# A gated attention block on one core: all query and key projections ahead of round 0's maxima, and round 1's stack sent from ScalarE's queue

## The chip, the core and the metric
The kernel runs on one core of a Trainium2 chip. Five engines work side by side and are joined by semaphores: TensorE (PE in the rows), VectorE (DVE), ScalarE (ACT), GpSimd (POOL) and SyncE (SP). SP and ACT each have a queue from which they send DMA transfers, and the core's sixteen DMA engines serve both queues. The time is that of the device in microseconds, from one execution of the whole program; smaller is better.

## The reference
Four batches of 512 tokens with 256 features pass through a gated cross attention of another kind and then through a block with two attention modules ("mixture of attentions") and a mixture of experts. The change lies in the attention modules, of which this is the core:

```
q = einsum('btd,mdhk->mbhtk', n1, mha_wq) + mha_bq      # M = 2 modules, 16 heads, 16 columns each
kk = einsum('btd,mdhk->mbhtk', n1, mha_wk) + mha_bk
v = einsum('btd,mdhk->mbhtk', n1, mha_wv) + mha_bv
scores = einsum('mbhtk,mbhsk->mbhts', q, kk) / sqrt(16)
attn = softmax(scores, axis=-1)
ctx = einsum('mbhts,mbhsk->mbthk', attn, v)
mha_probs = softmax(mean(n1, axis=1) @ mha_rw + mha_rb)  # the routing over the two modules
```

All data are float32.

## The kernel before
Every engine runs a program of its own, written by hand in the order in which it is to work; nothing is scheduled by a tool. `batch_row` is written once for each engine and runs for the four batches; the parts of one batch that the change touches lie in its middle.

**Projections.** `project_qk(n)`, n = 0 to 7, makes one block of 128 columns of the query (even n) or key (odd n), 128 x 512, in a bank of PSUM. Each passes through `high_part(n)` on ACT (line 627), which writes a rounded value to `q_hi` or into `k_parts`, and then through `low_part(n)` on DVE (line 903), which writes what the rounding lost. `qk_hi` and `qk_lo` count these. Block j = n // 2 holds heads 8j to 8j + 7, sixteen partitions each. `values(t)`, t = 0 to 3, makes the value product of 128 tokens, and `copy_values(t)` (ACT, line 631) moves it to `V`.

**Stacks.** The heads are treated in HT = 8 rounds; round r takes head r of each of the four blocks. A matmul needs its operands at fixed partitions, so four DMA transfers per round (line 408) copy sixteen partitions of `q_hi`, `q_lo` and `k_parts`, each to 32 partitions of `QS` and `KS`. `RING` = 4 slots hold four rounds. Round 0 is sent in pieces, by tiles (blocks j): tiles 0 and 1 as soon as four low parts are made, tile 2 after six, tile 3 after eight; `stacked_early` and `stacked` count the landings. SP sends all of them, in order.

**Maxima and scores.** The time of a batch is counted in steps of two products each, eight steps per round. `score_for_max` (line 1183) makes scores in banks 0 to 2, from which DVE takes the maxima of the rows (`maxima`, line 913); these run `LEAD` = 12 steps ahead of `score` (line 1192), whose result ACT exponentiates (line 672). In the text, step m is the m-th step of the maxima. When a round has all its maxima, DVE splits them (lines 941 and 942), PE transposes them (line 1262), DVE copies the result to `max_rows` (line 932), and ACT sends it by DMA into two more rows of `QS` (line 650). The first `score` of a round waits for that transfer (`max_stacked`). `value_product` (line 1216) multiplies the exponentials with `V`.

**The routing.** At step m = `ROUTE_STEP` = 5 PE multiplies the sum over the tokens with the router's weights, two steps later DVE mixes two biases with the result (lines 949 to 952).

## Time and profile before

| | |
|---|---|
| Median of 3 runs | 1089.21 us (1087.63 to 1090.51) |
| The profiled execution | 1088.56 us, of which the span of instructions is 1086.8 us |
| PE busy | 942.5 us (87%) |
| DVE busy | 647.8 us (60%) |
| ACT busy | 416.1 us (38%) |
| Mean granted clock of TensorE | 0.931 of full |

The time of the profiled execution is the span and 1.8 us around it. Rows name an engine, a line of the kernel and what it writes and reads (`KS<-k_parts`); "idle before" in brackets is the time for which the engine stood still, and the arrow says what ended it.

### The profile page before, as it was taken

How to read it: one execution, taken by the hardware profiler on the slowest of the kernel's cores; microseconds unless marked ns; L12 is line 12 of the kernel's file. 1: busy time of each engine (PE TensorE's matmuls, PEld its weight loads, DVE VectorE, ACT ScalarE, POOL GpSimd, SP SyncE). 2: the span in 40 equal slices, each digit the busy share in tenths (PEclk: the TensorE clock that was granted, in tenths of full speed). 3: DMA queues.
4: the chain of work that ended last, by engine and by line, in shares of the span. 5: the costliest groups of instructions: out<-in, count | busy, mean ns of one | idle time of the engine just before them, and what ended most of it. 6: DMA issues, size and time to landing. Idle time of an engine off the chain costs nothing.

```text
span 1086.8 us, 11890 instructions
## 1 busy us (share of the span) xinstructions
PE 942.5 (87%) x3889; PEld 530.2 (49%) x3889; DVE 647.8 (60%) x1281; ACT 416.1 (38%) x789; POOL 113.6 (10%) x96
## 2 busy tenths in 40 slices
PE   5894859999999868999999985999999985999957
PEld 2453335545566435544656533544555642555435
DVE  4756458883834567885462655888373445888231
ACT  2010217765221216766221222766422121676521
POOL 6013000000221200000220300000022200000000
PEclk9987969999999978999999996999999987899969
DMA  8000297812200277740220048780220028782020
GB/s 290 12 0 1 34 113 78 87 45 78 78 1 1 39 89 88 80 80 4 77 78 1 19 52 105 81 100 20 78 78 1 0 39 100 82 85 30 2 77 20
DMA packets 32805, 62.99 MB, mean 58 GB/s; under 512 B 4798, under 2 KB 24036, under 8 KB 29156
## 3 DMA queue, kind: packets, MB, share of 16 engines
q1 hardware_dynamic: 31136, 61.63, 35.5%
q8 instruction: 34, 0.56, 0.2%
q10 hardware_dynamic: 1412, 0.53, 0.2%
q14 instruction: 31, 0.25, 0.1%
q0 software_dynamic: 192, 0.01, 0.0%
HBM read 25.99 MB, written 2.10 MB: 26 GB/s over the span
## 4 chain that ended last, share of the span: by engine, by line
PE 50%; issue 27%; DMA 8%; DVE 6%; POOL 4%; SPq 2%; ACT 2%; POOLq 0%; DVEq 0%; ACTq 0%
PE PS L1032 21%; PE PS L1183 9%; PE PS L1216 8%; PE PS L1192 8%; DMA KS<-k_parts 4%; DMA QS<-max_rows 3%; SPq L408 2%; POOL rstd L483 2%; PE PS L1290 1%; DVE nat L762 1%; DVE neg_max L913 1%; DMA WO<-in_L_xattn_wo 1%; PE PS L1271 1%; DVE stats L741 1%; ACT PROB L672 1%
## 5 line engine op out<-in xcount | busy, mean ns | idle before, releaser
L913 DVE TENSOR_REDUCE neg_max<-PS 128x1 f32<-128x512 f32 x512 | 324.1, 682 | 101.1 <-PE PS L1183 97.8
L672 ACT ACTIVATE PROB<-PS 128x512 f32<-128x512 f32 x512 | 270.9, 601 | 178.8 <-PE PS L1192 177.7
L1183 PE MATMUL PS<-KS,QS 96*128 96x512 f32 x384 | 181.7, 497 | 65.9 <-DMA KS<-k_parts 46.7
L1183 PEld LDWEIGHTS PS<-KS,QS 96*128 96x128 f32 x384 | 80.0, 211 | 159.7 <-DVE neg_max L913 66.2
L1192 PE MATMUL PS<-QS,KS 98*128 98x512 f32 x384 | 156.9, 415 | 0.8 <-ACT PROB L672 0.8
L1216 PE MATMUL PS<-PROB,V 128*17 128x512 f32 x1024 | 133.9, 598 | 4.3 <-DMA QS<-max_rows 4.3
L483 POOL TENSOR_TENSOR rstd<-var_eps,minus_half 128x2 f32<-128x2 f32 (+1 forms) x40 | 33.5, 838 | 753.3 <-DVE var_eps L751 753.3
L1192 PEld LDWEIGHTS PS<-QS,KS 98*128 98x128 f32 x384 | 75.7, 199 | 20.6 <-ACT PROB L672 8.8
L565 ACT ACTIVATE geluT<-PS 128x512 f32<-128x512 f32 x32 | 19.1, 597 | 128.8 <-PE PS L1032 128.8
L1032 PE MATMUL PS<-W,hT 128*128 128x256 f32 x256 | 56.2, 380 | 3.7 <-DVE hT L863 3.7
L1032 PE MATMUL PS<-actT,W 128*128 128x512 f32 x128 | 58.3, 616 | 1.1 <-ACT actT L602 1.1
L1183 PE MATMUL PS<-KS_lent,QS_lent 96*128 96x512 f32 x128 | 55.2, 432 | 0.0
L1032 PEld LDWEIGHTS PS<-W,hT 128*128 128x128 f32 x256 | 48.3, 190 | 13.3 <-issue 6.9
L1192 PE MATMUL PS<-QS_lent,KS_lent 98*128 98x512 f32 x128 | 50.5, 435 | 2.4 <-ACT PROB L672 2.4
L825 DVE SCALAR_TENSOR_TENSOR X<-PS,out_w,X 128x512 f32<-128x512 f32 x16 | 12.0, 748 | 58.6 <-PE PS L1032 58.6
L1216 PEld LDWEIGHTS PS<-PROB,V 128*17 128x17 f32 x1024 | 17.4, 95 | 52.7 <-ACT PROB L672 20.9
L1032 PEld LDWEIGHTS PS<-actT,W 128*128 128x128 f32 x128 | 25.2, 198 | 32.0 <-issue 30.4
L602 ACT ACTIVATE actT<-PS,COLS 128x256 f32<-128x256 f32 x32 | 16.9, 560 | 62.0 <-PE PS L1075 61.9
L1183 PEld LDWEIGHTS PS<-KS_lent,QS_lent 96*128 96x128 f32 x128 | 24.2, 189 | 31.8 <-DVE neg_max L913 27.2
L1075 PE MATMUL PS<-ident,nat 128*128 128x128 f32 x96 | 16.4, 303 | 25.8 <-DVE nat L762 25.6
L1032 PE MATMUL PS<-n2T,EW1a 128*128 128x512 f32 x64 | 31.6, 644 | 6.2 <-DMA EW1a<-in_L_ffn_fw 6.2
L1032 PE MATMUL PS<-actT,MWK 128*128 128x512 f32 x64 | 37.0, 708 | 0.0
(155 smaller groups left out, 1151.8 us busy)
## 6 DMA issues: line engine op xcount, KB each, us to landing
KS<-k_parts SPq DMA_DIRECT2D x40, 256.0 KB, 8.8
W<-in_L_xattn_w SPq DMA_DIRECT2D x8, 1024.0 KB, 7.5
QS<-q_hi SPq DMA_DIRECT2D x20, 256.0 KB, 4.6
QS<-q_lo SPq DMA_DIRECT2D x20, 256.0 KB, 8.6
KS_lent<-k_parts SPq DMA_DIRECT2D x16, 256.0 KB, 8.4
x_in<-in_x SPq DMA_DIRECT2D x4, 512.0 KB, 3.7
emb<-in_ctx SPq DMA_DIRECT2D x4, 512.0 KB, 7.9
QS_lent<-q_hi SPq DMA_DIRECT2D x8, 256.0 KB, 6.5
```

The source lines that it names most:

```text
L408: sp.dma_start(dst.bitcast(F32), src.bitcast(F32)).then_inc(done.sem, 16)
L483: nc.gpsimd.tensor_tensor(rstd[:, h, 0:w], var_eps[:, h, 0:w], minus_half[:, 0:w], ALU.pow).then_inc(done.sem, 1)
L565: act.activation(geluT[:, i, :], PS[:, 6 + i % 2, :], ACT.Gelu).then_inc(gelu_made.sem, 1)
L602: a = act.activation(dst[:, i, h * HW:(h + 1) * HW], PS[:, bank + h, i * HW:(i + 1) * HW], ACT.Identity, scale=col(scale, i), bias=col(bia ...
L672: act.activation(PROB[:, blk % 2, s % NJ, half, :], PS[:, SCORE_BANK + u % SCORE_BANKS, :], ACT.Exp, scale=KD ** -0.5).then_inc(exped.sem, 1)
L825: nc.vector.scalar_tensor_tensor(X12[:, rows, :], PS[:, 6 + i, :].rearrange("p (a d) -> p a d", a=2), out_w[:, e:e + 1], X12[:, rows, :], ...
L913: nc.vector.tensor_reduce(neg_max[:, g % 2, c:c + 1], PS[:, n % MAX_BANKS, :], AX.X, ALU.max, negate=True).then_inc(max_red.sem, 1)
L1032: a = pe.matmul(dst, lhs(k), rhs(k), start=(k == 0), stop=(k == n - 1))
L1075: a = pe.transpose(PS[:, bank + h, at0:at0 + P], src[:, t, k * P:(k + 1) * P], ident[:, :])
L1183: pe.matmul(PS[:, n % MAX_BANKS, :], QS[slot][0:ROW_MAX, j, t * P:(t + 1) * P], KS[slot][0:ROW_MAX, j, :], start=True, stop=True).then_inc ...
L1192: pe.matmul(PS[:, SCORE_BANK + u % SCORE_BANKS, :], KS[slot][0:ROWS, j, st * P:(st + 1) * P], QS[slot][0:ROWS, j, :], start=True, stop=Tru ...
L1216: a = pe.matmul(PS[QUAD * j:QUAD * j + KD + 1, 6, :], V[:, st, HT * j + blk // 2, :], PROB[:, blk % 2, j, half, :], start=(st == 0), stop= ...
```

## The change
Four things are changed.

1. The eight projections stand in one piece ahead of all maxima, in banks 2 to 7, 3 and 4, and with them their high and low parts. The four value products go in among round 0's maxima, behind steps 1, 3, 4 and 6, and so does the routing product, which moves from bank 7 to bank 5.
2. Round 0's stack is sent in two halves (tiles 0 and 1, tiles 2 and 3) instead of a half and two quarters.
3. Round 1's stack is sent by ACT, when all parts are made, instead of by SP. `stack_round` becomes a function that takes the queue.
4. The transpose of a round's maxima stays behind the next round's first step, except for round 0's, which moves ahead of round 1's first maxima (`turn_max(1)`).

```diff
-EARLY_TILES = (slice(0, 2), slice(2, 3))
-EARLY = 4
+EARLY_TILES = (slice(0, 2), slice(2, 4))
+VALUE_STEPS = (1, 3, 4, 6)
 ROUTE_STEP = 5
+ROUTE_BANK = 5
+QK_BANKS = (2, 3, 4, 5, 6, 7, 3, 4)
...
+        def stack_round(eng, r, tiles, done):
+
+            n = (KD, 2, (tiles.stop - tiles.start) * T)
+            k = k_parts[KD * r:KD * r + KD, :, tiles, :].rearrange("p a j t -> p a (j t)")
+            for block, q_part in enumerate((q_hi, q_lo)):
+                q = q_part[KD * r:KD * r + KD, tiles, :].rearrange("p (a j) t -> p a (j t)", a=1).broadcast_to(n)
+                for dst, src in ((QS, q), (KS, k)):
+                    at0 = ROW_PARTS + 2 * KD * block
+                    dst = dst[r % RING][at0:at0 + 2 * KD, tiles, :].rearrange("p j t -> p (j t)")
+                    eng.dma_start(dst.bitcast(F32), src.bitcast(F32)).then_inc(done.sem, 16)
...
                 for tiles, done in zip(EARLY_TILES, stacked_early):
                     sp.wait_ge(qk_lo.sem, qk_lo.at(b, 2 * tiles.stop))
                     sp.wait_ge(qk_hi.sem, qk_hi.at(b, 2 * tiles.stop))
-                    stack_round(0, tiles, done)
-                sp.wait_ge(qk_lo.sem, qk_lo.at(b, 2 * NJ))
-                sp.wait_ge(qk_hi.sem, qk_hi.at(b, 2 * NJ))
-                stack_round(0, slice(EARLY_TILES[-1].stop, NJ))
-                for r in range(1, RING):
-                    stack_round(r)
+                    stack_round(sp, 0, tiles, done)
+                for r in range(2, RING):
+                    stack_round(sp, r, slice(0, NJ), stacked[r])
                 for r in range(RING, HT):
 
                     sp.wait_ge(scored.sem, scored.at(b, 2 * PER_ROUND * (r + 1 - RING)))
-                    stack_round(r)
+                    stack_round(sp, r, slice(0, NJ), stacked[r % RING])
...
-                for n in range(NJ):
+                for n in range(2 * NJ):
                     high_part(n)
-                for t in range(2):
-                    copy_values(t)
-                for n in range(NJ, 2 * NJ):
-                    high_part(n)
-                for t in range(2, NT):
+                act.wait_ge(qk_hi.sem, qk_hi.at(b, 2 * NJ))
+                act.wait_ge(qk_lo.sem, qk_lo.at(b, 2 * NJ))
+                stack_round(act, 1, slice(0, NJ), stacked[1])
+                for t in range(NT):
                     copy_values(t)
...
-                for n in range(NJ):
+                for n in range(2 * NJ):
                     low_part(n)
-                dve.wait_ge(mv_done.sem, mv_done.at(b, 1))
-                nc.vector.memset(V[:, :, :, KD:KD + 1], 1.0).then_inc(v_ones.sem, 1)
-                for m in range(EARLY):
-                    low_part(NJ + m)
-                    maxima(m)
-
-                for s in range(EARLY - LEAD, LAST_STEP + 1):
+
+                for s in range(-LEAD, LAST_STEP + 1):
...
-                for n in range(NJ):
+                for n in range(2 * NJ):
+                    if n == NJ and before is not None:
+                        pe.wait_ge(eo_added.sem, eo_added.at(before, 2 * TOP))
                     project_qk(n)
-                if before is not None:
-                    pe.wait_ge(eo_added.sem, eo_added.at(before, 2 * TOP))
 
                 def values(t):
 
                     if t >= 2:
                         pe.wait_ge(mv_copied.sem, mv_copied.at(b, t - 1))
+                    else:
+                        pe.wait_ge(qk_lo.sem, qk_lo.at(b, 5 + t))
                     product(PS[:, 6 + t % 2, :], lambda k: actT[:, k, t * P:(t + 1) * P],
                             lambda k: MWV[:, k, :, :].rearrange("p m d -> p (m d)"), ND).then_inc(mv_done.sem, 1)
-
-                for t in range(2):
-                    values(t)
 
...
-                    if u >= SCORE_BANKS:
+                    if u < SCORE_BANKS:
+                        pe.wait_ge(qk_lo.sem, qk_lo.at(b, 2 * NJ))
+                        if SCORE_BANK + u == ROUTE_BANK:
+                            pe.wait_ge(logits_made.sem, logits_made.at(b, 1))
+                    else:
...
-                for m in range(EARLY):
-                    project_qk(NJ + m)
-                    if m == 0:
-                        pe.wait_ge(stacked_early[0].sem, stacked_early[0].at(b, 4 * 16))
-                    for half in range(2):
-                        score_for_max(m, half)
-                for t in range(2, NT):
-                    values(t)
+                def turn_max(g):
+
+                    pe.wait_ge(max_split.sem, max_split.at(b, g))
+                    if g == 1:
+                        pe.wait_ge(mv_copied.sem, mv_copied.at(b, NT))
+                    if g >= 4:
+                        pe.wait_ge(cn_made.sem, cn_made.at(b, g - 3))
+                    pe.transpose(PS[0:2 * NT * NJ, 7, 0:P], max_parts[:, (g - 1) % 2, :], ident[:, :]).then_inc(max_turned.sem, 1)
...
-                        pe.wait_ge(stacked_early[1].sem, stacked_early[1].at(b, 4 * 16))
-                    if m < STEPS and i == (0 if g else 2 * EARLY_TILES[1].stop):
-                        pe.wait_ge(stacked[g % RING].sem, stacked[g % RING].at(b, 4 * 16 * (g // RING + 1)))
+                    for tiles, done in zip(EARLY_TILES, stacked_early):
+                        if m == 2 * tiles.start:
+                            pe.wait_ge(done.sem, done.at(b, 4 * 16))
+                    if m == PER_ROUND:
+                        turn_max(1)
+                    if PER_ROUND <= m < STEPS and i == 0:
+                        pe.wait_ge(stacked[g % RING].sem, stacked[g % RING].at(b, 4 * 16 * len(range(g % RING or RING, g + 1, RING))))
...
+                    if m in VALUE_STEPS:
+                        values(VALUE_STEPS.index(m))
                     if m == ROUTE_STEP:
 
-                        pe.wait_ge(mv_copied.sem, mv_copied.at(b, NT))
                         pe.wait_ge(sum_wide_made.sem, sum_wide_made.at(b, 1))
-                        product(PS[:, 7, 0:M], lambda k: sum_wide[:, k, :], lambda k: RW[:, k, :], ND).then_inc(route_done.sem, 1)
-                    if i == 0 and 1 <= g <= HT:
-
-                        pe.wait_ge(max_split.sem, max_split.at(b, g))
-                        if g == 1:
-                            pe.wait_ge(logits_made.sem, logits_made.at(b, 1))
-                        if r >= 2:
-                            pe.wait_ge(cn_made.sem, cn_made.at(b, r - 1))
-                        pe.transpose(PS[0:2 * NT * NJ, 7, 0:P], max_parts[:, (g - 1) % 2, :], ident[:, :]).then_inc(max_turned.sem, 1)
+                        product(PS[:, ROUTE_BANK, 0:M], lambda k: sum_wide[:, k, :], lambda k: RW[:, k, :], ND).then_inc(route_done.sem, 1)
+                    if i == 0 and 2 <= g <= HT:
+                        turn_max(g)
```

The rows of the programs show the order. On PE, from the value products of batch 0 on, before (`MWQ` and `MWK` are the weights of query and key, `MWV` those of values; `KS,QS` is a product for maxima):

```order
L1032 MATMUL PS<-MWV,actT 128x512 x4
L1032 MATMUL PS<-actT,MWQ 128x512 [waits qk_lo]
L1032 MATMUL PS<-actT,MWQ 128x512
L1183 MATMUL PS<-KS,QS 128x512 [waits stacked_early0]
L1183 MATMUL PS<-KS,QS 128x512
L1032 MATMUL PS<-actT,MWK 128x512 [waits qk_lo]
L1032 MATMUL PS<-actT,MWK 128x512
L1183 MATMUL PS<-KS,QS 128x512
L1183 MATMUL PS<-KS,QS 128x512 [waits max_red]
L1032 MATMUL PS<-actT,MWQ 128x512 [waits qk_lo]
L1032 MATMUL PS<-actT,MWQ 128x512
L1183 MATMUL PS<-KS,QS 128x512 [waits max_red] x2
```

The same place after the change, from the fifth projection on:

```order
L1022 MATMUL PS<-actT,MWQ 128x512 x2
L1022 MATMUL PS<-actT,MWK 128x512 x2
L1022 MATMUL PS<-actT,MWQ 128x512 [waits qk_lo]
L1022 MATMUL PS<-actT,MWQ 128x512
L1022 MATMUL PS<-actT,MWK 128x512 [waits qk_lo]
L1022 MATMUL PS<-actT,MWK 128x512
L1172 MATMUL PS<-KS,QS 128x512 [waits stacked_early0]
L1172 MATMUL PS<-KS,QS 128x512 x2
L1172 MATMUL PS<-KS,QS 128x512 [waits max_red]
L1022 MATMUL PS<-MWV,actT 128x512 [waits qk_lo]
L1022 MATMUL PS<-MWV,actT 128x512
L1172 MATMUL PS<-KS,QS 128x512 [waits max_red] x4
```

Projections 4 to 7 have moved ahead of the wait for `stacked_early0`; the value products that stood there now stand among the maxima, the first behind step 1. Further on, where steps 4 to 7 lie, before:

```order
L1032 MATMUL PS<-MWV,actT 128x512 [waits mv_copied]
L1032 MATMUL PS<-MWV,actT 128x512
L1032 MATMUL PS<-MWV,actT 128x512 [waits mv_copied]
L1032 MATMUL PS<-MWV,actT 128x512
L1183 MATMUL PS<-KS,QS 128x512 [waits max_red,stacked_early1]
L1183 MATMUL PS<-KS,QS 128x512 [waits max_red] x3
L1032 MATMUL PS<-RW,sum_wide 128x2 [waits sum_wide_made,mv_copied]
L1032 MATMUL PS<-RW,sum_wide 128x2
L1183 MATMUL PS<-KS,QS 128x512 [waits max_red,stacked0]
L1183 MATMUL PS<-KS,QS 128x512 [waits max_red] x3
L1183 MATMUL PS<-KS,QS 128x512 [waits max_red,stacked1]
L1183 MATMUL PS<-KS,QS 128x512 [waits max_red]
```

And after:

```order
L1172 MATMUL PS<-KS,QS 128x512 [waits max_red,stacked_early1]
L1172 MATMUL PS<-KS,QS 128x512 [waits max_red]
L1022 MATMUL PS<-MWV,actT 128x512 [waits mv_copied]
L1022 MATMUL PS<-MWV,actT 128x512
L1172 MATMUL PS<-KS,QS 128x512 [waits max_red] x2
L1022 MATMUL PS<-RW,sum_wide 128x2 [waits sum_wide_made]
L1022 MATMUL PS<-RW,sum_wide 128x2
L1172 MATMUL PS<-KS,QS 128x512 [waits max_red] x2
L1022 MATMUL PS<-MWV,actT 128x512 [waits mv_copied]
L1022 MATMUL PS<-MWV,actT 128x512
L1172 MATMUL PS<-KS,QS 128x512 [waits max_red] x2
L1195 MATMUL PS<-ident,max_parts 32x128 [waits mv_copied,max_split]
```

Values 2 and 3 stood ahead of the wait for `stacked_early1` and now stand behind it, and there is no wait for `stacked0` any more. SP's queue behind its first four transfers of batch 0, before (the last number is the elements per row, 512 for each tile):

```order
L408 DMA QS<-q_hi 32x1x512 [waits qk_hi,qk_lo]
L408 DMA KS<-k_parts 32x1x512
L408 DMA QS<-q_lo 32x1x512
L408 DMA KS<-k_parts 32x1x512
L408 DMA QS<-q_hi 32x1x512 [waits qk_hi,qk_lo]
L408 DMA KS<-k_parts 32x1x512
L408 DMA QS<-q_lo 32x1x512
L408 DMA KS<-k_parts 32x1x512
L408 DMA QS<-q_hi 32x1x2048
L408 DMA KS<-k_parts 32x1x2048
L408 DMA QS<-q_lo 32x1x2048
L408 DMA KS<-k_parts 32x1x2048
```

And SP's queue after the change, at the same place:

```order
L362 DMA QS<-q_hi 32x1x1024 [waits qk_hi,qk_lo]
L362 DMA KS<-k_parts 32x1x1024
L362 DMA QS<-q_lo 32x1x1024
L362 DMA KS<-k_parts 32x1x1024
L362 DMA QS<-q_hi 32x1x2048
L362 DMA KS<-k_parts 32x1x2048
L362 DMA QS<-q_lo 32x1x2048
L362 DMA KS<-k_parts 32x1x2048
```

ACT's program after the change, from the last high parts (line 619) over its new transfers to the copies of values:

```order
L619 ACTIVATE q_hi<-PS,COLS 128x512 [waits qk_done]
L619 ACTIVATE k_parts<-PS,COLS 128x512 [waits qk_done]
L362 DMA QS<-q_hi 32x1x2048 [waits qk_lo,qk_hi]
L362 DMA KS<-k_parts 32x1x2048
L362 DMA QS<-q_lo 32x1x2048
L362 DMA KS<-k_parts 32x1x2048
L623 ACTIVATE V<-PS 128x32x16 [waits mv_done] x4
L634 ACTIVATE mprob,small<-logits,small 128x2 [waits logits_made]
L641 DMA QS<-max_rows 2x16x128 [waits max_copied]
```

SP's first large transfers are now round 2's; round 1's stand in ACT's program between the last high part and the copies of values.

## Rows read from the trace of the kernel before

**Rows 1.** The list of waits (us, times, longest), and line L650's own.
```profile
PE PS L1183 <- DMA KS<-k_parts: 46.7, 8, 8.4
...
  PE PS L1183: 17.0, 4
```

**Rows 2.** Busy time by stretches of batch 0, with clock and DMA.
```profile
core 0: us, PE busy (x) PEld busy (x) DVE busy (x) ACT busy (x) POOL busy (x), PEclk, DMA share, GB/s
...
135.16:147.96 12.80, 3.95 (x14) 2.00 (x12) 6.58 (x16) 0.99 (x3) 2.34 (x1) 0.73 0.98 116
147.96:157.17 9.21, 4.95 (x9) 2.42 (x10) 5.06 (x9) 0.00 (x0) 0.00 (x0) 0.50 0.90 111
```

**Rows 3.** The chain of work of 104 to 170 us: start, duration, what.
```profile
116.33 0.72 SPq L408
...
123.31 0.73 PE PS L1183 x2
...
132.58 0.76 DVE k_parts L903
...
137.14 1.75 SPq L408
...
147.96 0.81 PE PS L1183
...
150.08 0.20 DVE max_rows L932
...
150.30 6.82 DMA QS<-max_rows
...
157.17 0.80 PE PS L1183
```

**Rows 4.** The timeline of batch 0: start, duration, engine, line, operation.
```profile
112.91 1.88 PE L1032 MATMUL PS<-actT,MWK 128*128 128x512 f32 x4
...
114.62 3.60 PE L1032 MATMUL PS<-MWV,actT 128*128 128x512 f32 x8
...
118.06 1.88 PE L1032 MATMUL PS<-actT,MWQ 128*128 128x512 f32 x4
...
120.69 0.75 DVE L903 SCALAR_TENSOR_TENSOR q_lo<-PS,COLS,q_hi 128x512 fp32r<-128x512 f32 x1 [3.84 <-ACT q_hi L627]
...
123.85 1.29 DVE L913 TENSOR_REDUCE neg_max<-PS 128x1 f32<-128x512 f32 x2 [2.40 <-PE PS L1183]
...
123.88 3.42 PE L1032 MATMUL PS<-actT,MWK 128*128 128x512 f32 x4
...
141.46 0.15 DVE L949 RECIPROCAL small<-small 128x1 f32<-128x1 f32 x1
...
142.30 0.48 DVE L952 SCALAR_TENSOR_TENSOR mix_bo<-mbo_row,mprob,mix_bo 128x256 f32<-128x256 f32 x1
```

**Rows 5.** Three stretches of 2 us: DMA share and GB/s stand last.
```profile
120.00:122.00 2.00, 0.00 (x0) 0.00 (x0) 0.75 (x1) 0.66 (x1) 0.00 (x0) 1.00 0.99 102
...
146.00:148.00 2.00, 0.04 (x1) 0.04 (x1) 0.00 (x0) 0.00 (x0) 0.00 (x0) 0.50 1.20 176
156.00:158.00 2.00, 0.83 (x2) 0.73 (x3) 0.00 (x0) 0.00 (x0) 0.00 (x0) 0.50 0.77 169
```

**Rows 6.** Stretches by the clock: the granted clock is the third number from the end.
```profile
124.00:127.50 3.50, 3.50 (x6) 1.43 (x5) 1.14 (x2) 0.17 (x1) 0.00 (x0) 0.51 0.00 0
127.50:131.00 3.50, 3.50 (x11) 1.89 (x10) 2.56 (x4) 1.21 (x2) 0.00 (x0) 1.00 0.19 30
141.20:161.60 20.40, 9.38 (x19) 5.88 (x20) 9.45 (x20) 2.39 (x4) 2.34 (x1) 0.50 0.95 112
```

**Rows 7.** DMA issues of 104 to 172 us: KB each, median us to landing.
```profile
KS<-k_parts SPq DMA_DIRECT2D x6, 256.0 KB, 8.9
...
KS<-k_parts SPq DMA_DIRECT2D x2, 128.0 KB, 4.4
...
KS<-k_parts SPq DMA_DIRECT2D x4, 64.0 KB, 2.3
```

More of the change, by code:

```diff
@@ L302, in build @@
         v_ones = count("v_ones", 1)
-        stacked = [count(f"stacked{s}", 4 * 16 * len(range(s, HT, RING))) for s in range(RING)]
+        stacked = [count(f"stacked{s}", 4 * 16 * len(range(s or RING, HT, RING))) for s in range(RING)]
         stacked_early = [count(f"stacked_early{i}", 4 * 16) for i in range(len(EARLY_TILES))]
@@ L395, in stack_rounds @@
             def stack_rounds(b, after):
-                def stack_round(r, tiles=slice(0, NJ), done=None):
-                    s = r % RING
-                    done = done or stacked[s]
-                    n = (KD, 2, (tiles.stop - tiles.start) * T)
-                    k = k_parts[KD * r:KD * r + KD, :, tiles, :].rearrange("p a j t -> p a (j t)")
-                    for block, q_part in enumerate((q_hi, q_lo)):
-                        q = q_part[KD * r:KD * r + KD, tiles, :].rearrange("p (a j) t -> p a (j t)", a=1).broadcast_to(n)
-                        for dst, src in ((QS, q), (KS, k)):
-                            at0 = ROW_PARTS + 2 * KD * block
-                            dst = dst[s][at0:at0 + 2 * KD, tiles, :].rearrange("p j t -> p (j t)")
-                            sp.dma_start(dst.bitcast(F32), src.bitcast(F32)).then_inc(done.sem, 16)
                 for tiles, done in zip(EARLY_TILES, stacked_early):
@@ L1152, in project_qk @@
                     m, half = j // (NJ // M), j % (NJ // M)
-                    if n >= NJ:
-                        last = max(k for k in range(n) if qk_bank(k) == qk_bank(n))
+                    if QK_BANKS.index(QK_BANKS[n]) < n:
+                        last = max(k for k in range(n) if QK_BANKS[k] == QK_BANKS[n])
                         pe.wait_ge(qk_lo.sem, qk_lo.at(b, last + 1))
-                    product(PS[:, qk_bank(n), :], lambda k: w[:, m, k, half * P:(half + 1) * P], lambda k: actT[:, k, :],
+                    product(PS[:, QK_BANKS[n], :], lambda k: w[:, m, k, half * P:(half + 1) * P], lambda k: actT[:, k, :],
                             ND).then_inc(qk_done.sem, 1)
@@ L1219, in value_product @@
                         a.then_inc(pv_done.sem, 1)
-                for s in range(EARLY - LEAD, LAST_STEP):
+                for s in range(-LEAD, LAST_STEP):
                     m, r = s + LEAD, s // PER_ROUND
```

13 lines of the change are left out of this document (7 added, 6 removed).

## Prediction

> **What bounds the kernel now.** I read the page first: TensorE is busy 942.5 of 1086.8 us (the table above), so what can be won is its idle time. The list of waits then says where that lies in this part of the program: TensorE waits eight times, 46.7 us together, for a stack transfer (`KS<-k_parts`), and four times, 17.0 us, for the row of maxima (`QS<-max_rows`) [rows 1]. That is three waits in each of the four batches, 63.7 us in all, and nothing outside them is touched by the change. The table by stretches of batch 0 shows them: of the 12.80 us from 135.16 TensorE works 3.95, of the next 9.21 us 4.95, and the clock is down at 0.50 of full (1.2 of 2.4 GHz) in the second [rows 2]. The other batches repeat it: 46.7 us in eight waits are 11.7 a batch, of which the one before round 1's first maxima takes up to 8.4 [rows 1].
>
> The chain of work gives the order of events in batch 0 [rows 3]. The fourth low part ends, SP sends the first half of round 0's stack at 116.33, it lands at 123.31. The last low part ends at 133.34 (132.58 + 0.76), then come round 0's last quarter and round 1's stack on the same queue, and round 1 has landed at 147.96: 14.6 us after its last input. Two maxima later VectorE copies the row of maxima (150.08), ACT sends it at 150.30, and scoring begins at 157.17. Everything after that moves as one block with this start, so the sum is: by how much does the copy at 150.08 move, and does the 6.9 us behind it (150.30 to 157.17) stay.
>
> **All eight projections first.** TensorE's work is the same, product for product. Now values 0 and 1 stand at 114.62 and project 4 starts at 118.06 [rows 4]; a product takes 1.72 us at full clock (118.06 - 114.62, two products, halved). After the change the fifth projection stands at 114.62, the eighth at 114.62 + 3 x 1.72 = 119.78. Its banks (3 and 4, read for the last time by low parts 1 and 2) are free by then. From the start of a projection to the end of its low part takes 121.44 - 118.06 = 3.38 us [rows 4], so the last low part ends at 123.16, against 133.34: the inputs of all stacks are ready 10.2 us sooner. In later batches the wait for `eo_added` moves ahead of projection 4; the store that waits for the same event goes out long before it, so it costs nothing.
>
> **First half of the maxima.** The four steps m = 0 to 3 start with the landing at 123.31 as before. TensorE has stood still for 1.8 us then (121.5 to 123.3) instead of 3.4; now, behind 3.4 us of rest, the clock is granted at 0.51 from 124 to 127.5 and a product takes 3.42 us [rows 4, 6]. Eight reductions need 8 x 0.64 = 5.1 us [rows 4]; values 0 and 1 among them leave VectorE without input for some 0.5 us each. They are done at about 129.4. This covers the two products that moved in; without that cover they would cost 3.4 us.
>
> **The second half of round 0 and round 1, now together.** At 123.2 SP issues tiles 2 and 3 of round 0 (four of 128 KB, 0.52 MB) and at the same moment ACT issues round 1 (four of 256 KB, 1.05 MB) [rows 7]. The wait of step m = 4 is for the first of these; call its landing E. Alone the same half stack took 123.31 - 116.33 = 7.0 us [rows 3]: 5.1 us at the 102 GB/s of the row [rows 5] and 1.9 us besides. So:
> - if the two streams don't hinder each other, E = 123.2 + 7.0 = 130.2;
> - if all 1.57 MB share the one rate at which a lone stream goes, 105 GB/s (102 in the row, rounded up since starts and ends overlap), and the pieces alternate (small of the one, large of the other, as many of each), both end together: 15.0 + 1.9, E = 140.1.
>
> Which? The queue never shows two stacks on two queues. But where one round's tail and the next round's head fly together, which read other partitions (16 rows each), the rate is 176 and 169 GB/s over 2 us, against 102 in the half stack's middle [rows 5]. So most of the limit sits with the sixteen source rows, not with the engines. I take 150 GB/s, nearer to these than to the lone stream since they hold slow flanks, with pieces that alternate: 1.57 MB in 10.5 us, + 1.9: E = 135.6.
>
> The Trainium skill ("SBUF — State Buffer", Door 1: The DMA port swizzle) states the same limit: sixteen partitions reach four ports, about 109 GB/s; the trace agrees with 102. It puts partitions 0 to 15 and 16 to 31 on different ports, and by an estimate from it alone both streams could reach 218 GB/s together, which would make E 132.3, the place of the second rival below. No row here shows that rate.
>
> **From E to the copy.** Four steps with values 2, values 3 and the routing product among them. At full clock: 0.54 until the first reduction, eight reductions 5.1, a gap of 0.75 in front of step 5 (step 4's pair on TensorE 0.45, values 2 1.72, then 0.4 to the first result: 2.6, while VectorE is free at 1.82) and in the same way 0.9 in front of step 7, routing's shift 0.3, the split of the maxima 0.5, the mixing of biases 1.3 (141.46 to 142.78), step 8's pair 1.3: 10.7 us [rows 4]. Before, values 2 and 3 lay ahead of step 4 and the mixing lay under the wait for round 1; both lose that cover here. The transpose of the maxima moves ahead of step 8's wait, which costs nothing but gains nothing either, since VectorE still copies behind step 8's reductions. With the clock at half each product takes 3.42 [rows 4]: step 5's maxima begin 4.8 us behind E instead of 2.6, step 7's 10.5 instead of about 6.4, and the whole takes 15.0. TensorE rests from 129.4 to 135.6; it fell behind rests of 3.4 and 8.3 us, so it falls here too. Behind the shorter rest it came back after 3.5 us of work, behind the longer one it stayed down for 20.4 us, in which TensorE was busy for 9.38 [rows 6]. I take 12.5 us, between the ends: copy at 148.1. Round 1 has landed with E, so its own wait is gone.
>
> **Behind the copy.** Scoring waits for ACT's small transfer, 6.9 us while SP's rounds fill the engines [rows 3]. Rounds 2 and 3 (2.1 MB at 105, 20 us) now run from 135.6 to 155.6, and the copy's transfer would land at 155.2: still beside them, so 6.9 stays. Bounds: 2.3 us if the engines are free, as the 64 KB pieces landed [rows 7]; 8 us if round 3 queues up more.
> ACT's four issues take about 0.7 us each, and 1.75 where a queue is full [rows 3]; so ACT is free by 130 at the latest. Behind them stand the copies of values 0 and 1, for which only values 2 and 3 wait, behind E: hidden.
>
> **Sum.** 150.1 - 148.1 = 2.0 us a batch, 8 us in four. The profiled execution took 1088.56 us (span 1086.8), so 1080.6; the median of the runs is 0.65 above it: 1081.
>
> **The rivals.**
> - *No contention* (0.15): E = 130.2, rest under 1 us, full clock, copy at 140.9, 9.2 us a batch: 1052. For it: the rates of 169 and 176. Against it: every engine serves both queues, and these rates lasted 2 us.
> - *Bytes shared equally* (0.17): the half stack is through when both streams have moved 0.52 MB: 1.05 MB at 150, + 1.9, E = 132.1. Rest 2.7 us, about 11 us to the copy, 143.1: 7 us a batch, 1061.
> - *Slower* (0.20): ACT's stream takes turns with the half stack that everybody waits for. Its price is the place of E; it decides from E = 150.1 - 12.5 = 137.6 on, that is, when the two move less than 1.57 MB in 12.5 us, 126 GB/s. At 105 GB/s E is 140.1, the copy stands at 152.6 to 155.1, 2.5 to 5 us a batch later: 1099 to 1109. For it: one 16 KB transfer beside SP's stream took 6.9 us, so queues do hold each other up. The Trainium skill speaks for it too ("DMA: Bandwidth & Descriptors", Issuing engines are not separate DMA queues): a second issuing engine saves issue time only. By that rule the time is this rival's; the trace has nothing with two large streams to test it.
> - *Given back* (0.08): the gain at the copy is real, but the small transfer waits longer behind rounds 2 and 3 (8 to 9 us): within 3 us of before.
> - My forecast holds 0.40, with its own range of 1074 to 1091 by the clock's two ends (E + 10.7 to E + 15.0).
>
> **Chances.** What this kernel's measurement can tell from no change is about 0.3%, 3.3 us. Faster: 0.15 + 0.17 + 0.33 of my case = 0.65. The same: 0.07 of my case and 0.08 = 0.15. Slower: 0.20. The range leaves out most of the no-contention case and the worst of the slow one: 1058 to 1098.
>
> **What the profile after should show.** The last low part ends about 18 us after the first projection starts in batch 0 (was 28). The wait of step 8 for `KS<-k_parts` (8.4) is gone, and a wait of about 6 us stands before step 4 in its place: four of them. A combined rate over 105 GB/s for some 10 us behind the second issue confirms the rate; a half stack that lands 12.4 us behind its issue confirms the alternation, 7 or 17 refutes it. The granted clock at 0.50 in the four steps behind it shows the price of the rest. What would make me wrong: E before 133 (I forecast too little), or beyond 138 (wrong sign), or a transfer of the row of maxima that no longer takes 6.9 us.

## The result: more than twice the gain that was forecast
The changed kernel takes 1071.02 us (median of 4, 1070.55 to 1074.27) against 1088.74 us (4 runs beside it, 1087.63 to 1090.51): a ratio of 0.985, 95% interval 0.982 to 0.987. That is 1.5% faster, clear of the spread of the runs and in the direction of the forecast: by 17.7 us, where 8 were expected. The profiled execution took 1074.27 us (span 1072.5, mean granted clock 0.943), the slowest of the four; its span is 14.3 us shorter than the one before. TensorE is as busy as it was, 941.9 us.

The list of waits after the change (engine and line, what ended the wait; us, times, longest) answers to [rows 1]. L1172 was L1183.

```profile
PE PS L1172 <- DMA KS<-k_parts: 27.5, 8, 5.5
PE PS L1172 <- DMA QS<-max_rows: 10.5, 4, 3.2
PE PS L1172 <- DVE neg_max L905: 7.0, 12, 1.3
...
PE PS L1195 <- DVE max_parts L932: 6.8, 6, 1.6
```

For the stacks TensorE waits 27.5 us instead of 46.7, for the row of maxima 10.5 instead of 17.0: together 25.7 us less. The second of these was to stay as it was. Not all of it is gained: TensorE now waits 13.8 us for VectorE's maxima and for their split, where before it waited 2.0:

```profile
PE PS L1183 <- DVE neg_max L913: 1.3, 4, 0.3
...
PE PS L1262 <- DVE max_parts L942: 0.7, 3, 0.3
```

25.7 - 11.8 = 13.9 us, and the span is 14.3 us shorter.

The chain of work of 104 to 170 us (start, duration, what) answers to [rows 3]:

```profile
104.35 16.66 PE PS L1022 x32
...
121.75 0.76 DVE k_parts L895
...
125.85 8.59 DMA KS<-k_parts
...
147.51 5.08 DMA QS<-max_rows
```

All eight projections run in one piece, the last low part ends at 122.51, SP sends the half stack (tiles 2 and 3 of round 0) at 122.53, it lands at 134.48, and the row of maxima is sent at 147.51 and awaited until 152.63. The timeline of the same stretch has the two queues and the waits, and answers to [rows 4] (the number behind the bracket is how long the engine stood still, and behind it what ended that):

```profile
122.53 0.57 SPq L362 DMA_DIRECT2D QS<-q_hi  x1
122.59 0.74 ACTq L362 DMA_DIRECT2D QS<-q_hi  x1
...
124.31 2.67 ACTq L362 DMA_DIRECT2D QS<-q_lo  x1
...
127.02 2.52 ACTq L362 DMA_DIRECT2D KS<-k_parts  x1
...
129.59 1.09 ACT L623 ACTIVATE V<-PS 128x512 f32<-128x512 f32 x2 [7.87 <-PE PS L1022]
...
134.48 1.22 PE L1172 MATMUL PS<-KS,QS 96*128 96x512 f32 x2 [5.08 <-DMA KS<-k_parts]
...
147.21 0.27 DVE L919 COPY max_rows<-PS 32x128 f32<-32x128 f32 x1
147.51 0.75 ACTq L641 DMA_DIRECT2D QS<-max_rows  x1
...
152.63 0.80 PE L1172 MATMUL PS<-KS,QS 96*128 96x512 f32 x1 [2.51 <-DMA QS<-max_rows]
```

Stretches of the same batch (columns as in [rows 2]; DMA share and GB/s stand last):

```profile
124.00:126.00 2.00, 2.00 (x6) 1.00 (x7) 1.68 (x3) 0.00 (x0) 0.00 (x0) 1.00 1.11 176
126.00:128.00 2.00, 1.68 (x7) 0.92 (x6) 1.65 (x4) 0.00 (x0) 0.00 (x0) 1.00 0.88 135
...
136.00:138.00 2.00, 2.00 (x3) 0.68 (x2) 0.60 (x1) 0.00 (x0) 0.00 (x0) 0.50 0.95 98
...
142.00:144.00 2.00, 1.33 (x5) 0.43 (x3) 1.33 (x5) 0.87 (x3) 0.00 (x0) 1.00 0.83 184
...
150.00:152.00 2.00, 0.12 (x1) 0.00 (x0) 1.07 (x2) 0.00 (x0) 0.00 (x0) 0.50 0.69 79
152.00:154.00 2.00, 1.36 (x3) 1.16 (x4) 0.53 (x1) 0.10 (x1) 0.00 (x0) 0.50 0.02 7
```

Two streams together move 135 to 176 GB/s; alone SP's goes at 98 again, and it is through by about 152. The clock stands at 0.50 behind the wait and is back by 142.

### The profile page after: what moved, and what is told of

The parts are those of the page before. It is cut to its first block, busy times and chain, and to the rows that moved or that the text cites. A ratio compares the mean times of both kernels' runs of the same rounds, so it can differ in the third digit from the quotient of the medians.

```text
span 1072.5 us, 11874 instructions
## 1 busy us (share of the span) xinstructions
PE 941.9 (88%) x3889; PEld 530.1 (49%) x3889; DVE 648.9 (61%) x1281; ACT 415.8 (39%) x789; POOL 113.7 (11%) x96
## 4 chain that ended last, share of the span: by engine, by line
PE 53%; issue 26%; DMA 7%; DVE 6%; POOL 4%; ACT 3%; SPq 2%; POOLq 0%; DVEq 0%; ACTq 0%
PE PS L1022 23%; PE PS L1172 9%; PE PS L1209 8%; PE PS L1185 8%; DMA KS<-k_parts 3%; DMA QS<-max_rows 2%; POOL rstd L475 2%; PE PS L1281 1%; SPq L362 1%; DVE nat L754 1%; DMA WO<-in_L_xattn_wo 1%; PE PS L1262 1%; DVE stats L733 1%; ACT PROB L663 1%; PE PS L1065 1%
## 5 line engine op out<-in xcount | busy, mean ns | idle before, releaser
L1172 PE MATMUL PS<-KS,QS 96*128 96x512 f32 x384 | 178.6, 488 | 45.1 <-DMA KS<-k_parts 27.5
L1172 PEld LDWEIGHTS PS<-KS,QS 96*128 96x128 f32 x384 | 79.1, 209 | 138.0 <-DVE neg_max L905 68.9
L475 POOL TENSOR_TENSOR rstd<-var_eps,minus_half 128x2 f32<-128x2 f32 (+1 forms) x40 | 33.5, 838 | 722.9 <-DVE var_eps L743 722.9
L1172 PE MATMUL PS<-KS_lent,QS_lent 96*128 96x512 f32 x128 | 55.3, 432 | 0.0
L1172 PEld LDWEIGHTS PS<-KS_lent,QS_lent 96*128 96x128 f32 x128 | 24.2, 189 | 31.8 <-DVE neg_max L905 27.2
L623 ACT ACTIVATE V<-PS 128x512 f32<-128x512 f32 x16 | 9.1, 596 | 77.1 <-PE PS L1022 69.8
```

Source lines behind the costliest of these rows:

```text
L475: nc.gpsimd.tensor_tensor(rstd[:, h, 0:w], var_eps[:, h, 0:w], minus_half[:, 0:w], ALU.pow).then_inc(done.sem, 1)
L1172: pe.matmul(PS[:, n % MAX_BANKS, :], QS[slot][0:ROW_MAX, j, t * P:(t + 1) * P], KS[slot][0:ROW_MAX, j, :], start=True, stop=True).then_inc ...
```

## Experiments
One number compares the kernels: when scoring begins, counted from the first projection of its batch (the start of the first score product, behind the wait for the row of maxima). Beside it stands when the row of maxima was copied. The last column is the four gains in the start of scoring added up, next to how much shorter the profiled span is than before's 1086.8.

| kernel | median us (runs) | ratio [95%] | copied at, 4 batches | scoring begins at, 4 batches | sum of gains / span |
|---|---|---|---|---|---|
| before | 1088.74 (4) | | 45.1 42.1 42.2 43.3 | 52.8 50.0 50.1 50.8 | |
| after | 1071.02 (4) | 0.985 [0.982, 0.987] | 42.9 40.6 40.1 40.2 | 48.9 46.4 46.1 46.9 | 15.4 / 14.3 |
| sp_round1 | 1050.55 (4) | 0.965 [0.962, 0.968] | 35.7 33.6 33.9 33.5 | 43.4 41.4 41.2 41.2 | 36.4 / 38.2 |
| act_round2 | 1098.70 (7) | 1.009 [1.006, 1.012] | 47.9 44.9 45.0 45.9 | 56.0 53.2 53.1 53.4 | -11.9 / -11.7 |
| act_round3 | 1080.10 (7) | 0.992 [0.989, 0.995] | 44.0 40.9 41.3 41.0 | 50.8 47.9 45.9 48.8 | 10.2 / 8.9 |
| late_act_round1 | 1082.96 (10) | 0.995 [0.993, 0.998] | 46.5 45.1 43.2 42.7 | 51.5 48.5 48.0 48.8 | 6.9 / 7.5 |
| before_act | 1083.07 (10) | 0.995 [0.994, 0.997] | 47.2 44.3 45.5 44.1 | 52.1 48.8 50.0 49.1 | 3.8 / 5.5 |
| hold_round3 | 1065.88 (4) | 0.979 [0.977, 0.981] | 44.9 40.3 40.2 40.3 | 48.3 43.7 43.6 43.7 | 24.4 / 24.8 |
| keep_clock | 1071.12 (4) | 0.984 [0.981, 0.987] | 40.3 39.7 39.5 37.9 | 46.5 46.3 46.2 45.9 | 18.8 / 19.5 |
| sp_round1_spread | 1070.31 (4) | 0.983 [0.980, 0.985] | 36.5 33.6 33.6 33.5 | 45.0 42.5 42.3 42.1 | 31.8 / 20.5 |
| half_round2 | 1063.31 (4) | 0.978 [0.975, 0.981] | 35.8 33.9 33.9 33.6 | 39.2 37.2 37.2 37.0 | 53.0 / 25.3 |
| half_rounds_1_2 | 1063.24 (4) | 0.979 [0.975, 0.983] | 35.2 33.0 32.9 33.0 | 40.7 37.2 36.9 37.2 | 51.6 / 29.8 |

Each ratio is to the kernel before on the same chip (medians 1088.2 to 1089.3 there). The sums are of rounded entries. In all kernels but the last three the sum is the span's gain within 2 us: there the start of scoring decides the time.

### Round 1 back on SP's queue (sp_round1)
The projections stay first, ACT sends nothing, and SP sends round 1 behind the half stack.

```diff
-                for r in range(2, RING):
+                for r in range(1, RING):
                     stack_round(sp, r, slice(0, NJ), stacked[r])
...
                 for n in range(2 * NJ):
                     high_part(n)
-                act.wait_ge(qk_hi.sem, qk_hi.at(b, 2 * NJ))
-                act.wait_ge(qk_lo.sem, qk_lo.at(b, 2 * NJ))
-                stack_round(act, 1, slice(0, NJ), stacked[1])
```

> The changed kernel with round 1's stack sent by SP, behind round 0's second half, and rounds 2 and 3 behind it; ACT sends no stack. Theory 1 (the second queue costs the half stack its place: two streams take turns): the half stack lands 7 us behind its issue instead of 12, the copy of the maxima's row comes about 5.7 us sooner (round 1 lands 16.9 us behind the issue and is then the last), but the row's transfer is back at 6.9 us: about 4 us a batch less, near 1055 us. Theory 2 (the gain of the change is the second queue's higher rate): without it round 1 lands late, the wait stands before step 8 again, and the time is that of the changed kernel or more, 1071 to 1080.

Measured: 1050.55 us, the fastest kernel of all, 20.5 us below the changed one. Its timeline in batch 0:

```profile
123.07 0.57 SPq L362 DMA_DIRECT2D QS<-q_hi  x1
...
139.38 0.96 PE L1169 MATMUL PS<-KS,QS 96*128 96x512 f32 x3 [1.43 <-DMA KS<-k_parts]
...
141.43 0.78 ACTq L638 DMA_DIRECT2D QS<-max_rows  x1
...
148.23 0.80 PE L1169 MATMUL PS<-KS,QS 96*128 96x512 f32 x1 [4.20 <-DMA QS<-max_rows]
```

Before step 4 TensorE no longer waits in this batch (up to 0.7 us in the others); round 1 lands 16.3 us behind the half stack's issue (139.38 - 123.07), and that costs 1.4. The row of maxima is copied 6 to 7 us earlier than in the changed kernel, while its transfer is back at 6.8 us. Theory 1 had the mechanism and was 4.5 us too slow. So the parts of the change pull against each other: without ACT's queue the others together, of which the projections' move is the largest, are worth 38 us of span, and ACT's queue takes 20.5 (medians) to 23.9 (spans) of them back. What each of the others is worth alone was not measured.

### Another round, and another moment, on ACT's queue (act_round2, act_round3, late_act_round1)
In act_round2 and act_round3 ACT sends round 2 or 3 at the place where it sent round 1, and SP the others in order. In late_act_round1 ACT sends round 1 only behind its second copy of values.

```diff
-                for r in range(2, RING):
+                for r in (1, 3):
...
-                stack_round(act, 1, slice(0, NJ), stacked[1])
+                stack_round(act, 2, slice(0, NJ), stacked[2])
```

> The changed kernel with ACT's queue sending round 2 at that place, and SP round 1 behind the half stack, then round 3. Round 2 is read from partitions 32 to 47, round 1 from 16 to 31, round 0 from 0 to 15. Theory P (the rate is bound by the ports of the sixteen source partitions, and 0 to 15 and 32 to 47 share theirs): the two streams together move 105 GB/s, the half stack lands 16 to 17 us behind its issue instead of 12, round 1 after that: 1085 to 1095 us. Theory Q (two queues raise the rate whatever they read): the half stack lands after 12 us as before and round 1 about 10 us later: 1070 to 1076 us.

> The changed kernel with ACT's queue sending round 3 (read from partitions 48 to 63) beside the half stack (0 to 15), SP rounds 1 and 2. It is the twin of act_round2, whose half stack came 17.4 us behind its issue. If it is the source rows that count, and 0 to 15 share theirs with 32 to 47 but not with 16 to 31 or 48 to 63, the half stack lands after 12 us, as with round 1. If the order or the slot counts, after 17. Round 1 lands some 9 us behind the half stack, so the time is 1070 to 1082 by the first, 1090 and more by the second.

Timeline and two stretches of act_round2, then the timeline of act_round3:

```profile
124.46 0.57 SPq L362 DMA_DIRECT2D QS<-q_hi  x1
...
126.25 3.94 ACTq L362 DMA_DIRECT2D QS<-q_lo  x1
...
141.92 1.22 PE L1172 MATMUL PS<-KS,QS 96*128 96x512 f32 x2 [9.12 <-DMA KS<-k_parts]
```

```profile
128.00:130.00 2.00, 2.00 (x6) 0.91 (x4) 0.25 (x2) 0.00 (x0) 0.00 (x0) 0.77 0.96 98
...
132.00:134.00 2.00, 0.81 (x2) 0.00 (x0) 0.32 (x1) 0.00 (x0) 0.00 (x0) 1.00 1.11 115
```

```profile
123.83 0.57 SPq L362 DMA_DIRECT2D QS<-q_hi  x1
...
136.95 1.22 PE L1172 MATMUL PS<-KS,QS 96*128 96x512 f32 x2 [4.76 <-DMA KS<-k_parts]
```

The half stack lands 17.5 us behind its issue beside round 2, and 13.1 us beside round 3, at equal bytes (11.95 beside round 1); the four batches of a kernel agree within 0.4 us. The combined rate is 98 to 117 GB/s with round 2 (126 to 140 in act_round2) and 117 to 170 with round 3 (126 to 136 in act_round3). What differs is the source: round 0 reads partitions 0 to 15, round 1 16 to 31, round 2 32 to 47, round 3 48 to 63. The destination partitions are the same for all rounds (`at0` in `stack_round` does not depend on r); the slot of the ring changes with the round, and late_act_round1 below speaks against it. So the limit of a stream sits with its sixteen source partitions, and 0 to 15 and 32 to 47 share it. That is the mapping in the Trainium skill ("SBUF — State Buffer", Door 1: The DMA port swizzle): 32 partitions on, the same port. With round 2 the kernel is 0.9% slower than before, and 3.7 us slower than the slow end of what was expected (1085 to 1095); the prediction's slower rival needed a landing more than 14.4 us behind the issue, and here it is. With round 3 the time lies in the expected range (1080.1 in 1070 to 1082).

The edit of late_act_round1 against the changed kernel:

```diff
-                act.wait_ge(qk_hi.sem, qk_hi.at(b, 2 * NJ))
-                act.wait_ge(qk_lo.sem, qk_lo.at(b, 2 * NJ))
-                stack_round(act, 1, slice(0, NJ), stacked[1])
                 for t in range(NT):
                     copy_values(t)
+                    if t == 1:
+                        act.wait_ge(qk_hi.sem, qk_hi.at(b, 2 * NJ))
+                        act.wait_ge(qk_lo.sem, qk_lo.at(b, 2 * NJ))
+                        stack_round(act, 1, slice(0, NJ), stacked[1])
```

> The changed kernel, with ACT issuing round 1 behind its second copy of values, some 7 us later, when the half stack is through. By the theory of turns the half stack lands 7 us behind its issue again (the wait before step 4 is gone), and round 1 then takes turns with round 2: it lands 15 us behind its own issue, at about 22 us behind the half stack's, and the wait stands before step 8: near 1066 to 1072 us, still 15 us and more over sp_round1. By the rival (only the first moments of two queues cost something) round 1 lands as soon as SP's did: 1050 to 1055 us.

```profile
122.39 0.57 SPq L362 DMA_DIRECT2D QS<-q_hi  x1
...
129.36 0.74 ACTq L362 DMA_DIRECT2D QS<-q_hi  x1
129.61 0.73 PE L1173 MATMUL PS<-KS,QS 96*128 96x512 f32 x2 [0.35 <-DMA KS<-k_parts]
...
148.66 4.95 PE L1173 MATMUL PS<-KS,QS 96*128 96x512 f32 x8 [8.72 <-DMA KS<-k_parts]
```

The expectation was missed, to the slow side (1082.96 against 1066 to 1072). The half stack comes in time, but SP has begun round 2 by then, and round 1 now shares with rounds 2 and 3: it needs 19.3 us from its own first issue (129.36 to 148.66), and step 8 waits 8.7 us. The wait has moved, not gone: whatever shares with the transfer that is awaited next makes it late. Two stretches tell the partners apart:

```profile
134.00:136.00 2.00, 1.76 (x6) 0.61 (x4) 1.47 (x5) 0.00 (x0) 0.00 (x0) 1.00 1.17 213
...
142.00:144.00 2.00, 0.00 (x0) 0.00 (x0) 0.00 (x0) 0.00 (x0) 1.68 (x1) 0.50 1.09 111
```

ACT's stream moves from about 134 on, by the packets in the trace, and round 2 has landed at 140.7. From 134 to 140, beside round 2 (partitions 32 to 47), the two go at 184 to 213 GB/s; from 142 to 148, beside round 3 (48 to 63), at 86 to 115. Round 1 reads 16 to 31. This is the pattern of act_round2 and act_round3 the other way round: the round that was the slow partner of round 0 is the fast one of round 1. So it is neither round 2 nor its slot that is slow, but the pair of sources. Why ACT's stream starts only some 4.5 us behind its first issue is not shown.

### Only round 1 on ACT, the order as it was (before_act)
The kernel before, with round 1's stack sent by ACT. `stack_round` is again a function that takes the queue, as in the changed kernel; that part is left out here.

```diff
-                for r in range(1, RING):
-                    stack_round(r)
+                for r in range(2, RING):
+                    stack_round(sp, r, slice(0, NJ), stacked[r])
...
                 for n in range(NJ, 2 * NJ):
                     high_part(n)
+                act.wait_ge(qk_hi.sem, qk_hi.at(b, 2 * NJ))
+                act.wait_ge(qk_lo.sem, qk_lo.at(b, 2 * NJ))
+                stack_round(act, 1, slice(0, NJ), stacked[1])
```

> The kernel before, with this alone: round 1's stack sent by ACT, when the last low part is made, beside SP's last quarter of round 0 and round 2. Theory 1 (streams take turns, 150 GB/s together): round 1 shares with the quarter and then with round 2, so it lands at about 149 instead of 148, and the row's transfer gets shorter by 1 to 2 us: 1084 to 1090, no clear change. Theory 2 (the queue itself brings the gain): round 1 lands 4 us sooner, 1070 to 1076.

Measured: 1083.07 us, 0.5% faster, 0.9 us under theory 1's range (1084 to 1090) and far from theory 2's. The timeline of batch 0:

```profile
134.28 0.57 SPq L364 DMA_DIRECT2D QS<-q_hi  x1
134.34 0.74 ACTq L364 DMA_DIRECT2D QS<-q_hi  x1
...
141.28 0.61 PE L1032 MATMUL PS<-RW,sum_wide 128*128 128x2 f32 x4 [3.09 <-ACT V L628]
...
146.61 3.82 PE L1183 MATMUL PS<-KS,QS 96*128 96x512 f32 x6 [4.72 <-DMA KS<-k_parts]
...
152.96 0.27 DVE L932 COPY max_rows<-PS 32x128 f32<-32x128 f32 x1
```

The same mechanism in another place. Beside ACT's stream round 0's last quarter, 0.26 MB, lands 12.3 us behind its issue (134.28 to 146.61), and TensorE now waits 4.7 us for it before step 6, where before there was no wait. Round 1 is there by then, so step 8's wait of 8.3 is gone, but steps 6 and 7, the split and the mixing of biases lie behind the wait instead of under it, and from its end to the copy it takes 6.4 us instead of 2.1 (147.96 to 150.08 in [rows 3]). The copy comes 0.8 to 3.3 us later in the batch, and only the row's transfer is cheaper (a wait of at most 1.4 us, was up to 4.4). SP's stream is not at its end there; it goes on for 12 us (94 GB/s still in 162 to 164). What ends is round 2, some 3 us behind the row's issue (more on this in the part on the prediction). TensorE also waited 3.1 us for a copy that stood behind ACT's issues.

### The row of maxima alone in the queues (hold_round3)
The changed kernel; SP sends round 3 only when the row of maxima has landed. (Nobody waits for the semaphore `wait_carrier`.)

```diff
                 for r in range(2, RING):
+                    if r == 3:
+                        sp.wait_ge(max_stacked[0].sem, max_stacked[0].at(b, 16))
+                        sp.sem_inc(wait_carrier, 1)
                     stack_round(sp, r, slice(0, NJ), stacked[r])
```

> The changed kernel, with SP holding round 3's stack back until round 0's row of maxima has landed. If that transfer takes 5.1 us in the changed kernel only because rounds 2 and 3 fill the engines, it now takes 2.5 to 4 us (round 2 may still be in flight), and the time falls by 1 to 2.6 us a batch: 1061 to 1067 us. If the transfer is slow by itself (small rows, few engines), nothing moves: 1071. Round 3 is needed 16 us later, so its delay is hidden in both.

```profile
150.40 0.27 DVE L922 COPY max_rows<-PS 32x128 f32<-32x128 f32 x1
150.70 0.75 ACTq L644 DMA_DIRECT2D QS<-max_rows  x1
153.13 0.57 SPq L362 DMA_DIRECT2D QS_lent<-q_hi  x1
```

Alone the 16 KB land in 2.4 us (150.70 to 153.13, where SP goes on), TensorE hardly waits for them (0.4 us in batch 0), and scoring begins 2.4 to 3.2 us earlier in batches 1 to 3 at the same copy. In batch 0 the copy comes 2.1 us later than in the changed kernel: the granted clock from the landing to the copy is 0.62 there, and 0.77 in the others. The time, 1065.88 us, lies in the expected range. This is the term of the forecast taken by itself: the transfer of the row costs 2.4 us alone, 6.8 in the middle of SP's stream, and 5.1 in the changed kernel, whose stream was at its end.

### The clock kept up (keep_clock)
The changed kernel with two products that nobody reads in the wait before step 4.

```diff
                         if m == 2 * tiles.start:
+                            if m:
+                                pe.wait_ge(qk_lo.sem, qk_lo.at(b, 2 * NJ))
+                                for _ in range(2):
+                                    product(PS[:, 4, :], ...)
                             pe.wait_ge(done.sem, done.at(b, 4 * 16))
```

> The changed kernel, with two products that nobody reads (bank 4, four matmuls) put on TensorE in its wait for the second half stack. If the low clock behind that wait is what makes the four steps take 12.7 us and more instead of 10.7, they now take 10.7 to 11.5, and the time falls by 1 to 2 us a batch: 1063 to 1067 us. If the clock costs nothing there, 1071.

```profile
135.62 0.73 PE L1172 MATMUL PS<-KS,QS 96*128 96x512 f32 x2 [1.71 <-DMA KS<-k_parts]
...
145.66 0.27 DVE L919 COPY max_rows<-PS 32x128 f32<-32x128 f32 x1
...
151.25 0.80 PE L1172 MATMUL PS<-KS,QS 96*128 96x512 f32 x1 [2.68 <-DMA QS<-max_rows]
```

In batch 0 it takes 10.0 us from the landing to the copy instead of 12.7, at a granted clock of 0.97 instead of 0.77: the low clock costs 2.7 us there. The two products don't always keep it up: in the other batches it is 12.2, 12.0 and 10.5 us, at 0.81, 0.84 and 0.94. But in the median nothing is gained (1071.12 against 1071.02), and the expected 1063 to 1067 were missed. In batches 1 to 3 the row is copied 0.6 to 2.3 us earlier, and the start of scoring moves by -0.2 to +1.0 us only, because the row's transfer then waits until SP's stream has ended (up to 4.5 us instead of 3.2). There the copy no longer decides; the row is let through when round 3 has landed, within 0.2 us. (The profiled span is 5.2 us below after's, 2.4 of it in batch 0, where the copy still decided; the medians don't show it.)

### More engines for the row (sp_round1_spread)
sp_round1 with the row of maxima sent as two transfers of 8 KB, meant to go over more of the DMA engines. The semaphores then count 32 for a row instead of 16, which is left out here.

```diff
-                    act.dma_start(dst.rearrange("a j (n c) -> a (j n) c", c=P), max_rows[:, r % 2, :])...
+                    for a in range(2):
+                        rows = slice(a * NT * NJ, (a + 1) * NT * NJ)
+                        act.dma_start(dst.rearrange("a j (n c) -> a (j n) c", c=P)[a:a + 1], max_rows[rows, r % 2, :])...
```

> The kernel of sp_round1, with the transfer of the row of maxima sent as two, one for each of the two rows of QS, sixteen pieces each, so that all sixteen DMA engines may take part instead of two. If the 6.8 us are the turns that sixteen small pieces on two engines wait behind SP's large ones, the transfer lands in 3 to 4.5 us and scoring starts 2.3 to 2.9 us sooner in each batch: 1039 to 1043 us. Rival: the slowest of sixteen busy engines decides, and ACT issues twice: no gain, 1050 to 1053 us.

```profile
143.38 3.29 ACTq L640 DMA_DIRECT2D QS<-max_rows  x2
...
150.99 0.80 PE L1171 MATMUL PS<-KS,QS 96*128 96x512 f32 x1 [5.00 <-DMA QS<-max_rows]
```

Both expectations were missed: it is 20 us slower than sp_round1. The row takes 7.6 us instead of 6.8, and TensorE waits 11.5 us for the later rounds' rows, where sp_round1 waits 4.3. That is 7 of the 11 us between the two last numbers of its table row; the rest is open. The two issues take 3.3 us of ACT, which makes the exponentials. Whether more DMA engines took part is not shown.

### Stacks in halves, held back (half_round2, half_rounds_1_2)
sp_round1 with round 2 (and in the second kernel round 1 too) sent in halves; SP waits for round 0's row between the halves of round 2.

```diff
-                for r in range(2, RING):
-                    stack_round(sp, r, slice(0, NJ), stacked[r])
+                for r in range(1, RING):
+                    if r in (2,):
+                        stack_round(sp, r, slice(0, 2), stacked_half[r])
+                        if r == 2:
+                            sp.wait_ge(max_stacked[0].sem, max_stacked[0].at(b, 16))
+                            sp.sem_inc(wait_carrier, 1)
+                        stack_round(sp, r, slice(2, NJ), stacked[r])
+                    else:
+                        stack_round(sp, r, slice(0, NJ), stacked[r])
...
```

> The kernel of sp_round1, with round 2's stack in two halves, and SP waiting between them until round 0's row of maxima has landed (round 3 behind the second half). If that transfer's 6.8 us in sp_round1 are turns behind large pieces, it now meets 3 us of a half stack in pieces half as large and lands in 3 to 4.5 us; scoring then starts when the remaining maxima allow, 2.5 us sooner a batch, and the second half (needed 10 us later) is there in time: 1039 to 1043 us. If the second half comes late, it is 1050 or more.

> As half_round2, with round 1's stack in two halves too, so that its first maxima wait for 0.5 MB instead of 1. The wait of 1.4 us before step 8 goes, the copy of the row comes 1 to 1.4 us sooner, but its transfer then meets the end of round 1's second half: between 0 and 1.2 us a batch less than half_round2, 1035 to 1042 us.

Scoring begins 4.0 to 4.2 us earlier a batch than in sp_round1 in half_round2 (2.5 were expected) and 2.7 to 4.3 in half_rounds_1_2, and yet both kernels are 13 us slower than sp_round1, where 1035 to 1043 us were expected. The second half does not come late: TensorE waits 13.4 us for stacks in half_round2, 12.6 in sp_round1. Of half_round2 the list of waits and the timeline of batch 1, whose first projection starts at 355.40:

```profile
PE PS L1214 <- DMA QS<-max_rows: 22.5, 7, 4.7
```

```profile
400.09 2.66 SPq L363 DMA_DIRECT2D KS_lent<-k_parts  x1
...
401.26 0.66 ACTq L646 DMA_DIRECT2D QS<-max_rows  x1
...
408.92 1.91 PE L1214 MATMUL PS<-PROB,V 128*17 128x512 f32 x8 [4.65 <-DMA QS<-max_rows]
```

Round 1's row now flies beside the stream that was held back, and TensorE waits 4.65 us for it, 22.5 us in all where sp_round1 waits 4.3 for later rows. Behind the wait the clock falls again (0.73 in the mean of 409.0 to 420.7, against 1.00 in sp_round1's same work): from the second copy to the third it takes 19.8 us instead of 12.1. The gain of one round was given back in the next, and more.

## Why the prediction was right in sign and short in size
- **The projections first**: right. Forecast 18.2 us from the first projection to the end of the last low part, measured 18.2 (104.35 to 122.51).
- **The half stack beside round 1**: right. Forecast 12.4 us from issue to landing, measured 11.95 (122.53 to 134.48) and 11.9 to 12.2 over the batches, at 135 to 176 GB/s where 150 was taken; waits of 5.1 to 5.5 us before step 4 where about 6 was forecast. That the source partitions set the rate was an argument then; act_round2, act_round3 and late_act_round1 show it. The rule that a second issuing engine saves only issue time (the Trainium skill, "DMA: Bandwidth & Descriptors", Issuing engines are not separate DMA queues) does not hold for the rate here: the two streams went at 135 to 176 GB/s, where one alone goes at about 100. With sources that share their limit (98 to 117) the trace agrees with it. But one queue too reaches 176 where one round hands over to the next [rows 5]. So it may be the different sources in flight together that raise the rate, and not the second queue as such; whether SP alone could do it, with the pieces of the half stack and of round 1 issued in turn, was not tried.
- **From the landing to the copy**: right, 12.5 forecast, 12.6 to 12.9 measured in the four batches, at a granted clock of 0.77. The 12.5 was taken between two ends with no rule for the place, and there is luck in that: keep_clock's batch 0 took 10.0 us at 0.97 and hold_round3's 14.5 at 0.62, near the two ends. Over the four batches the copy came 9.0 us earlier (2.2 + 1.5 + 2.1 + 3.1); forecast 8.0.
- **Behind the copy**: wrong, and this is the step that failed. It said that rounds 2 and 3 run from 135.6 to 155.6 beside the row's transfer, "so 6.9 stays". Measured, SP's stream was through at about 152, the row took 5.1 us, and from the copy to the start of scoring it was 1.7, 2.1, 1.9 and 0.8 us shorter than before: 6.5 us that the sum had at nothing. The mis-sized term is the 6.9 us of the row's transfer. 9.0 + 6.5 = 15.5, for the span's 14.3. By an estimate from the stretches, some 0.15 MB of the 2.1 had left before the landing, which itself came 1.1 us sooner than forecast, and the rest moved in 17 to 17.5 us, at 111 to 115 GB/s, where 105 was taken: it holds a stretch at 184 (142 to 144), where round 2 hands over to round 3 and the source partitions change, as [rows 5] had shown for two other such places. So the row's transfer met the last 5 us of the stream, not its middle. With no stream at all it takes 2.4 us (hold_round3), which bounds what there was to gain.
- **What the 6.9 us were**: not the price of a small transfer beside a stream, but the time that the round in flight still needed. Before the change round 2 lands 7.2 to 7.4 us behind the row's issue (four batches), and the row is let through after 6.6 to 7.0; after the change round 3 lands 5.1 to 5.6 us behind it, and the row takes 5.0 to 5.8; in before_act it is 2.9 to 3.1 and 3.6 to 4.0, with a whole round still to come. In 30 of the 32 batches of the eight kernels that don't hold SP's stream back or cut the row in two, the row comes through within 1 us of the landing of the round in flight; in two (act_round3's batch 2, keep_clock's batch 0) it comes 2 to 3 us before. Why it waits for the round is not shown. sp_round1's 6.8 us have the same source: its round 2 has 6.7 to 7.0 us left.
- **What was not priced**: that the change is the sum of a large gain and a large loss. The forecast treated the second queue as what makes the reordering pay; sp_round1 shows the reverse, 38 us without it and 18 with it. The first rival's "no contention" (9.2 us a batch, 1052) has the size that sp_round1 gives only by luck, not by its mechanism: it is one stream that nobody hinders, not two that don't hinder each other.
- **Still open**: the medians differ by 17.7 us and the profiled spans by 14.3. The copy (1.0 us over its forecast) and the part behind it (6.5) account for the spans only. The profiled execution was 3.3 us slower than the median of its kernel; no trace of a faster one exists, so where those 3 us lie is not shown.

## What to carry to other kernels
Order DMA transfers by who is awaited next, and put a second queue beside a stream only when nobody waits for that stream: sharing raised the total rate by half and still made the awaited transfer 5 us later. Before two streams are overlapped, look at the source partitions of both; and price a small transfer by what the round in flight still needs at its issue, not by what it took elsewhere.
